# The first rows of Wq over two load queues and two summing engines, small loads behind them

**Profile.** One profiled execution on the slowest core, in us unless ns is written; L12 is line 12 of the kernel. 1 busy time (PEld: TensorE's weight loads), 2 busy tenths in 40 slices (PEclk: granted clock), 3 DMA queues, 4 the chain that ended last, 5 costly groups with the idle time before them and its releaser, 6 DMA issues.

```text
span 518.0 us, 7794 instructions
## 1 busy us (share of the span) xinstructions
PE 508.5 (98%) x2798; PEld 442.7 (85%) x2798; DVE 356.4 (69%) x763; ACT 276.4 (53%) x510; POOL 263.3 (51%) x212
## 2 busy tenths in 40 slices
PE   9999999999999999999999999999999999999995
PEld 8888888888888888888889899989899899998984
DVE  5888747468899478968738566664666646665587
ACT  6566757566653367354664736453364533644230
POOL 2133459074693000097762837839388393872803
PEclk9999999999999999999999999999999999999999
DMA  6878670113395966996895520822809237030103
GB/s 220 271 247 322 245 244 0 40 42 112 99 311 185 401 260 239 363 349 204 317 341 197 162 84 22 304 103 81 305 22 312 94 141 248 28 135 22 61 22 142
DMA packets 48565, 94.49 MB, mean 182 GB/s; under 512 B 2944, under 2 KB 21504, under 8 KB 48400
## 3 DMA queue, kind: packets, MB, share of 16 engines
q1 hardware_dynamic: 46800, 88.49, 48.9%
q10 hardware_dynamic: 1728, 5.52, 3.2%
HBM read 75.12 MB, written 18.87 MB: 181 GB/s over the span
## 4 chain that ended last, share of the span: by engine, by line
PE 88%; DVE 5%; DMA 2%; ACT 2%; issue 1%; POOL 1%; DVEq 0%; POOLq 0%; SPq 0%
PE ps L1485 27%; PE ps L1564 18%; PE ps L1453 17%; PE ps L1583 12%; PE ps L1523 5%; PE ps L1545 4%; PE ps L1554 2%; DMA bt_raw<-bts_scratch 2%; DVE xs L978 1%; PE ps L1572 1%; DMA wq_raw<-in_wq 1%; POOL xs L524 1%; DVE a L1136 1%; DVE xs L1176 1%; PE ps L1536 0%
## 5 line engine op out<-in xcount | busy, mean ns | idle before, releaser
L1485 PE MATMUL ps<-ring,lhs 128*128 128x512 f32 x672 | 153.8, 390 | 0.0
L1485 PEld LDWEIGHTS ps<-ring,lhs 128*128 128x128 f32 x672 | 126.0, 188 | 26.6 <-issue 0.5
L1564 PE MATMUL ps<-art,xnt 128*128 128x288 f32 x768 | 108.3, 298 | 0.5 <-DVE xnt L978 0.4
L1564 PEld LDWEIGHTS ps<-art,xnt 128*128 128x128 f32 x768 | 103.3, 189 | 1.8 <-DVE xs L1176 0.8
L1453 PE MATMUL ps<-wq,wk 128*128 128x512 f32 x384 | 87.4, 390 | 0.2 <-ACT wq L686 0.2
L1453 PEld LDWEIGHTS ps<-wq,wk 128*128 128x128 f32 x384 | 72.1, 188 | 15.4 <-issue 0.4
L1583 PE MATMUL ps<-bt,zs 128*128 128x512 f32 x294 | 72.9, 395 | 0.0
L524 POOL TENSOR_TENSOR cn<-cn_raw,cn 128x512 fp32r<-128x512 f32 x32 | 42.3, 1345 | 52.8 <-ACT cn L656 52.8
L1583 PEld LDWEIGHTS ps<-bt,zs 128*128 128x128 f32 x294 | 53.8, 188 | 10.4
L524 POOL TENSOR_TENSOR lhs<-lraw,lhs 128x512 fp32r<-128x512 f32 x24 | 39.1, 1659 | 30.0 <-DVE lraw L978 16.6
L978 DVE TENSOR_TENSOR ring<-bq,ring 128x512 fp32r<-128x512 f32 x40 | 40.5, 1039 | 14.5 <-ACT ring L656 14.5
(11 more groups left out here) (155 smaller groups left out, 776.5 us busy)
## 6 DMA issues: line engine op xcount, KB each, us to landing
bq<-in_ctx_t SPq DMA_DIRECT2D x8, 1024.0 KB, 9.5
g_scratch<-a SPq DMA_DIRECT2D x8, 1024.0 KB, 7.6
xt<-in_x_t SPq DMA_DIRECT2D x8, 1024.0 KB, 7.3
gb<-g_scratch SPq DMA_DIRECT2D x8, 1024.0 KB, 9.7
xs<-in_x SPq DMA_DIRECT2D x16, 512.0 KB, 4.2
cn_raw<-in_ctx SPq DMA_DIRECT2D x16, 512.0 KB, 8.4
out_x<-xs SPq DMA_DIRECT2D x32, 256.0 KB, 2.2
xbuf<-in_x ACTq DMA_DIRECT2D x10, 512.0 KB, 3.8
```

Of the source, the lines that this page charges most:

```text
L1485: last = nc.tensor.matmul(ps[:, s % 2 * 4 + b, :], lhs[m][:, a, k, b * P:(b + 1) * P], ring[:, k, c, :], start=(k == 0 and q == 0), stop=( ...
L1564: last = nc.tensor.matmul(ps[:, 2 * i + h, 0:ZC], xnt[i][:, a, k, :], art[:, c, k, h, :], start=(n < 2), stop=(n >= 46))
```

**Timings so far.**

| what | value |
| --- | --- |
| median of three runs | 520.01 us (519.76 to 520.06) |
| the profiled execution | 519.82 us |
| its span in the trace | 518.0 us |
| TensorE busy | 508.5 us (98%), 2,798 matmul records |
| VectorE, ScalarE, GpSimd busy | 356.4, 276.4, 263.3 us |
| the weight product (L1453) | 384 products, 87.4 us busy |
| granted TensorE clock, mean | 0.998 |

**Task.**

```python
Q = einsum('btx,dx->btd', layernorm(x), Wq) + bq
K = einsum('bpx,dx->bpd', ctx, Wk) + bk
attn = softmax(einsum('btd,bpd->btp', Q, K) / 32)
x = x + tanh(g_xattn[0]) * einsum('btp,bpd->btd', attn, ctx)
x = x + tanh(g_ffn[0]) * ffn(layernorm(x))
```

**Modification.** The second half of the first block of Wq is loaded by ScalarE's queue, ahead of the first rows of Wk and the small constants, and no longer by SyncE's queue. VectorE sums that half; ScalarE sums the first half alone. The identity and the keys are loaded behind the second block, and the two tanh of the gates are taken after the second block's Wk copy, not before the first sum. The counts in the waits on the sums follow.

```diff
@@ block.sync
-                for h in range(2):
+                for h in range(1 if k == 0 else 2):
                     cols = slice(h * H2, (h + 1) * H2)
                     sp.dma_start(wq_raw[:, k % 2, cols], wq_d[k * P:(k + 1) * P, cols])\
                         .then_inc(wq_in[k % 2][h], 16)
                 if k > 0:
                     load_wk(k)
-                else:
+                if k == 1:
                     sp.dma_start(ident[:], ident_d).then_inc(ident_in, 16)
                     sp.dma_start(kt[:], keys_t).then_inc(rk_in, 16)
...
-            sp.wait_ge(sum_done, 2 * KD)
+            sp.wait_ge(sum_done, 2 * KD - 1)
@@ block.scalar
+            act.dma_start(wq_raw[:, 0, H2:D], wq_d[0:P, H2:D]).then_inc(wq_in[0][1], 16)
+            act.dma_start(wk_raw[:, 0, :], wk_d[0:P, 0:H2]).then_inc(wk_in[0], 16)
             act.dma_start(small[:], smalls).then_inc(const_in, 16)
-            act.dma_start(wk_raw[:, 0, :], wk_d[0:P, 0:H2]).then_inc(wk_in[0], 16)
-            act.wait_ge(const_in, 16)
-            nc.scalar.activation(tanh_g[:], small[:, 2 * KD:2 * KD + 2], ACT.Tanh).then_inc(tanh_done, 1)
...
-                for h in range(2):
+                for h in range(1 if k == 0 else 2):
                     cols = slice(h * H2, (h + 1) * H2)
                     act.wait_ge(wq_in[k % 2][h], 16 * (k // 2 + 1))
-                    n = 2 * k + h
+                    n = 2 * k + h - (k > 0)
...
                 split_wk(k)
+                if k == 1:
+                    act.wait_ge(const_in, 16)
+                    nc.scalar.activation(tanh_g[:], small[:, 2 * KD:2 * KD + 2], ACT.Tanh).then_inc(tanh_done, 1)
@@ block.vector
-                dve.wait_ge(sum_done, 2 * k + 2)
+                if k == 0:
+
+                    dve.wait_ge(wq_in[0][1], 16)
+                    own.done(nc.vector.tensor_reduce(row_sum_w[:, 0, 1:2], raw[:, H2:D], AX.X, ALU.add))
+                dve.wait_ge(sum_done, 2 * k + 1)
```

**Forecast.** TensorE was taken to set the time, idle only 0.17 us before its first real product, so at most that is gained: 520.01 - 0.1 = 519.9 us, between 519.4 and 520.4 us in 8 cases of 10.

**After the run.** Run time stayed within half a per cent, up by 0.43%.

The changed kernel took 523.02 us (median of 22 runs, 520.91 to 524.64); the kernel before, run beside it, 520.07 us (519.70 to 523.82). The ratio is 1.0043, with a 95% interval of 1.0032 to 1.0054: slower by 0.4%. The medians alone differ by 2.95 us (0.57%); the ratio is taken over all the runs, and those of the changed kernel fall into two groups, seven of 520.91 to 521.90 us and fifteen of 522.66 to 524.64 us. The profiled execution took 523.01 us, with a span of 521.2 us against 518.0 us.

What follows compares the result with a forecast made beforehand.

Steps and rivals of the forecast that it cites:

- The operands could be ready 0.5 to 1 us sooner.: Ahead of the first product: a ScalarE sum (0.72 us) and the tanh leave the chain, Wq's second half lands before 4.62 us.
- The named way to a slower kernel: First Wk rows, behind 256 KB and beside the second block's, land 1.8 us later; first product about 1.4 us; 521.4 us.
- At most 0.17 us reaches the end.: TensorE's idle time between the warm-up's end (6.48 us) and first product (6.65 us) caps the gain at 0.17 us.
- The second block's operands came in time: Second block's first copies end at 11.90 us, before the first block's 24 products end at 12.1 us, even 0.17 us earlier.

**Why the prediction was wrong.**

The prediction was 519.9 us, between 519.4 and 520.4 us, with 4% for slower by over 0.2%; measured were 523.02 us, slower by 0.43% (0.32% to 0.54%).

**The main cause.** The first 128 rows of Wk, without which no product can start, landed at 6.65 us and not at 4.9 us. The change did two things to the loads. It put 256 KB of Wq ahead of these rows on ScalarE's queue. And by moving the loads of the identity and the keys (64 and 4 KB) behind the second block, it let the second block's loads be issued about 0.9 us earlier (from 1.2 us, where they would have come at 2.1 us; before the change they came at 2.6 us), beside the rows that were needed first. With the identity and keys alone put back in front, the kernel took 520.16 us, as before; with the second block held back until the Wk rows were there, 519.84 us. Neither of the two moves cost anything by itself: the reordering alone took 520.34 us (ratio 1.0000), the 256 KB ahead of the Wk rows without the reordering 520.16 us. Together they made TensorE wait 1.92 us, and its granted clock then fell to half for about 3.5 us. Of the 3.2 us by which the span grew, 1.41 us are the later first product and 1.5 us the slower products. SyncE's issues of Wq rows (start, us, count) in the kernel before, in the changed one and with the identity and keys back in front show the move; the first and the third line are the second block's two, and of the three in the middle line the first is the first block's:

```profile
2.58 0.90 SPq L324 DMA_DIRECT2D wq_raw<-in_wq  x2
0.74 1.33 SPq L324 DMA_DIRECT2D wq_raw<-in_wq  x3
2.11 0.90 SPq L324 DMA_DIRECT2D wq_raw<-in_wq  x2
```

The 256 KB of Wq ahead are not the only companion with which the reordering costs time. With the second half of Wq back on SyncE's queue and the Wk rows first on ScalarE's, the kernel took 523.37 us; there the second half of Wq came late, at 5.80 us, and the Wk rows at 5.0 us.

This table puts the runs side by side ("last landing" is the last to arrive of the first block's three 256 KB transfers; "idle" is TensorE's idle time before the first product, in the profiled execution; "product" is TensorE's busy time in the weight product; the kernel before took 520.09 us beside the two runs that move only the identity and keys, and 520.32 us beside the other experiments):

| loads and computation | last landing | first product | idle | product | median |
| --- | --- | --- | --- | --- | --- |
| before | 4.9 us | 6.65 us | 0.16 us | 87.4 us | 520.07 us |
| changed | 6.65 us | 8.06 us | 1.92 us | 88.9 us | 523.02 us |
| changed, second block held back | 4.84 us | 6.25 us | 0.51 us | 87.6 us | 519.84 us |
| changed, identity and keys in front | 5.29 us | 6.70 us | 0.84 us | 87.3 us | 520.16 us |
| changed, second half back on SyncE's queue | 5.80 us | 8.61 us | 3.18 us | 90.0 us | 523.37 us |
| changed, 16 warm-up products | 6.54 us | 7.95 us | 1.31 us | 87.3 us | 521.25 us |
| before, identity and keys behind | 5.1 us | 6.88 us | 0.58 us | 87.3 us | 520.34 us |
| before, sum and tanh moved | 4.9 us | 6.66 us | 0.89 us | 87.3 us | 520.04 us |

**"The operands could be ready 0.5 to 1 us sooner."** This step of the prediction failed: it left the Wk rows at their old time. It counted the computation that the change took off the chain (a ScalarE sum, 0.72 us, and the tanh) and one landing, that of the second half of Wq. That part happened: the mean was ready at 5.14 us, 0.6 us sooner than before (5.74 us). But a product needs Wk as well, and Wk had arrived only just before it was needed: it landed at 4.9 us, and its copy was taken up at 5.27 us. A transfer with 0.4 us to spare was moved behind 256 KB and beside another 512 KB, and was kept in the sum at its old time. These are the two rows of the kernel before, the Wk copy and the mean:

```profile
5.27 0.61 ACT L656 ACTIVATE wk<-wk_raw 128x512 fp32r<-128x512 f32 x1
5.59 0.15 DVE L1017 TENSOR_SCALAR neg_mean_w<-mv 128x1 f32<-128x1 f32 x1
```

The moved computation by itself was worth nothing (520.04 us, first product at 6.66 us): with the loads in their old order the second half of Wq still landed at 4.67 us, and VectorE's sum behind it took 0.69 us where ScalarE's had taken 0.72 us.

**The named way to a slower kernel.** The prediction did name this one, the Wk rows late by 1.8 us behind the 256 KB and beside the second block, and priced it at 521.4 us. The delay was 6.65 - 4.9 = 1.75 us and the first product 1.41 us later, almost exactly that. In part this is luck: the 1.8 us were put together from two steps of 0.9 us, and with the 256 KB still ahead but the second block held back the rows landed at 4.84 us, not late at all. This way was given far too small a chance, and its price left out the clock: the changed kernel's fifteen slower runs took 522.7 to 524.6 us, while seven of the 22 took 520.9 to 521.9 us. The profiled run is one of the fifteen; that the others lost their clock in the same place is not shown, but their mean granted clock (0.990 to 0.997) lies mostly below that of the seven (0.996 to 0.999). With four more warm-up products, which shorten the pause to 1.31 us and leave the loads as they are, all 12 runs took 520.9 to 522.1 us and the profiled one has no stretch at half clock. That is the price of the late start alone, about what had been named.

The page "TensorE: Matmul & The Clock Gate" of the Trainium skill names, in its "Part 1: The HAM clock gate", two levels of this clock, 1.2 and 2.4 GHz, and says that it returns to the lower one when the engine has been idle. The trace agrees: after 1.92 us of standing still the granted clock fell to 0.50, about 1 us into the products, and after 0.16 us it stayed at 1.00.

**"At most 0.17 us reaches the end."** The upper bound was read from one execution, in which the twelve warm-up products lasted 5.49 us. In the other profiles the same twelve lasted 4.44 to 5.32 us and ended as early as 5.43 us. Idle time before the first product was 0.89 us with the sums alone moved, though that product started at the same 6.66 us. So the gap was read too firmly from one execution, and a start 0.4 us earlier was open: with the second block held back the first product started at 6.25 us, though the time (519.84 us, ratio 0.9980 to 1.0001) is not clearly better.

**What held.** The second block's operands came in time in every profile, and from the first product on TensorE did not wait again in the weight product: 2.9 of the 3.2 us of longer span are lost by about 13 us.

**What stays open.** Why the Wk rows lose so much when both moves come together, and little from either alone, was not settled. The constants (9 KB), which the change put behind the Wk rows, were not moved alone; two runs that kept them there lost nothing (519.84 and 520.16 us). In the first 7 us of the changed kernel SyncE's queue moved 1.09 MB and ScalarE's 0.53 MB, and ScalarE's 512 KB of rows were complete only at 6.65 us. The 16 transfer engines were busy at a share of 0.89 to 1.08 in each microsecond from 2.5 to 7.5 us, and of 0.90 to 1.06 in the kernel before, so they had little room in either. The page "DMA: Bandwidth & Descriptors" of the Trainium skill says, under "Issuing engines are not separate DMA queues", that transfers from several issuing engines run on the same 16 engines and interleave. The runs agree in so far as the second queue brought no visible gain in bandwidth: 1.63 MB had moved by 7 us, against 1.70 MB in the kernel before, and what was issued earlier pushed other transfers back.

**What to carry to other kernels.**

Before moving a load, list every operand that the first product needs and when each landed against when it was taken up; one with 0.4 us to spare can become the one that sets the start. Small loads that nothing waits for yet ahead of a big one can act as a delay that keeps bandwidth for the transfers needed first: here two issues of 0.42 us each made 2.9 us of difference (523.02 against 520.16 us), and an explicit wait ahead of the second block did as well. A pause of TensorE at the start is to be priced with the clock that follows it: here 1.4 us of late start became 3 us.

**What the runs showed of the hardware that was not expected.**

The warm-up products do not last the same from profile to profile. Each product leaves two records, which overlap; a record takes 421 ns in the median (411 ns with sixteen products). In the kernel before, no record was shorter than 421 ns; in the other profiles the shortest took 274 or 275 ns, and twelve products took 4.44 to 5.32 us. Sixteen took 5.65 us where twelve had taken 5.14 us, so that four more cost 0.5 us and not the 1.7 us that twelve in 5.14 us would give, in one profile of each. The granted clock reads 1.00 through all of this, so it does not show where the change of pace comes from.

A low granted clock came with the pause but not at once: in the changed kernel the products began at 8.06 us at a clock of 1.00, which fell at about 9.0 us. In the run with 3.18 us of idle time it fell before the products began, to 0.79 in the stretch from 7 to 8 us, and it cost more (90.0 us of products).
